# Turning the logits in 32x32 blocks on VectorE, and one product for each group statistic

**Profile.** One profiled execution on the slowest core, in us unless ns is written; L12 is line 12 of the kernel. 1 busy time (PEld: TensorE's weight loads), 2 busy tenths in 40 slices (PEclk: granted clock), 3 DMA queues, 4 the chain that ended last, 5 costly groups with the idle time before them and its releaser, 6 DMA issues.

```text
span 491.6 us, 8889 instructions
## 1 busy us (share of the span) xinstructions
PE 465.9 (95%) x3664; PEld 216.2 (44%) x3664; DVE 257.4 (52%) x681; ACT 202.8 (41%) x403; POOL 25.1 (5%) x37
## 2 busy tenths in 40 slices
PE   5998899989999999999999999999999999789995
PEld 2353353534453445433553456344534454235431
DVE  6757551576167627564557536762565045923321
ACT  1043554356334544374436444554246343612100
POOL 1000000100010001000100001000100000000000
PEclk9999799999999999999999999999999999979999
DMA  8901860189039914693449523980329141501144
GB/s 227 211 0 40 174 131 28 50 183 203 28 93 206 231 38 117 146 241 87 113 90 258 131 62 86 250 195 22 101 50 206 47 118 27 136 10 44 45 113 102
DMA packets 51860, 57.02 MB, mean 116 GB/s; under 512 B 5686, under 2 KB 42444, under 8 KB 50892
## 3 DMA queue, kind: packets, MB, share of 16 engines
q1 hardware_dynamic: 51820, 56.45, 49.1%
HBM read 17.95 MB, written 16.78 MB: 71 GB/s over the span
## 4 chain that ended last, share of the span: by engine, by line
PE 85%; DVE 6%; ACT 3%; SPq 2%; DMA 2%; issue 1%; POOL 0%; ACTq 0%; POOLq 0%
PE conv_ps L440 33%; PE wide L518 12%; PE mats L538 6%; PE wide L507 6%; PE wide L573 5%; PE conv_ps L643 4%; PE wide L492 4%; PE mats L556 3%; PE wide L528 2%; ACT raw L1117 2%; PE mats L544 2%; DVE band L897 2%; PE cols L450 2%; DVE bn L932 1%; DMA xin<-x 1%; PE mats L462 1%
## 5 line engine op out<-in xcount | busy, mean ns | idle before, releaser
L440 PE MATMUL conv_ps<-band,conv_w 128*64 128x512 f32 x768 | 181.5, 602 | 1.6 <-DVE x L776 1.4
L440 PEld LDWEIGHTS conv_ps<-band,conv_w 128*64 128x64 f32 x768 | 48.3, 135 | 85.5 <-issue 74.7
L776 DVE SCALAR_TENSOR_TENSOR x<-conv_ps,x 128x512 f32<-128x512 f32 x64 | 43.9, 686 | 57.7 <-PE conv_ps L440 57.1
L1117 ACT ACTIVATE raw<-wide,neg_max 128x512 f32<-128x512 f32 x64 | 43.1, 685 | 58.6 <-PE wide L507 58.6
L1047 ACT ACTIVATE band<-x,neg_mr,rstd 64x4096 f32<-64x4096 f32 x15 | 57.0, 3803 | 21.6 <-PE conv_ps L440 13.0
L1134 ACT ACTIVATE x<-wide,mean_x 128x512 f32<-128x512 f32 x64 | 39.5, 686 | 58.9 <-PE wide L573 58.8
L518 PE MATMUL wide<-band,weight_sb 128*64 128x462 f32 (+1 forms) x192 | 59.2, 773 | 3.8 <-DVE band L897 3.8
L932 DVE BATCH_NORM_STATS2 bn<-x 128x6 f32<-128x512 f32 x64 | 40.1, 682 | 33.8 <-ACT x L1134 33.8
L884 DVE TENSOR_SCALAR_CACHE_REDUCE raw<-wide 128x512 f32<-128x512 f32 x64 | 40.4, 688 | 9.5 <-PE wide L492 9.4
L803 DVE BATCH_NORM_STATS2 bn<-xin 128x6 f32<-128x512 f32 x64 | 38.9, 678 | 2.9 <-DMA xin<-x 2.9
L964 DVE COPY sums<-cols 128x2 f32<-128x2 f32 x8 | 1.3, 159 | 63.9 <-PE cols L687 63.9
(11 more groups left out here) (107 smaller groups left out, 376.6 us busy)
## 6 DMA issues: line engine op xcount, KB each, us to landing
out<-x SPq DMA_DIRECT2D x128, 128.0 KB, 2.4
band<-band SPq DMA_DIRECT2D x29, 503.8 KB, 6.1
xin<-x SPq DMA_DIRECT2D x28, 512.0 KB, 8.5
kT<-kT SPq DMA_DIRECT2D x14, 196.0 KB
kT<-kT_ends SPq DMA_DIRECT2D x14, 196.0 KB
xin<-x SPq DMA_DIRECT2D x8, 192.0 KB, 4.4
weight_sb<-weights SPq DMA_DIRECT2D x1, 816.5 KB, 7.5
xin<-x SPq DMA_DIRECT2D x4, 128.0 KB, 5.4
```

What stands on the lines that cost most here:

```text
L440: mm = nc.tensor.matmul(conv_ps[64 * h:64 * h + 64, c % CONV_BANKS, :], conv_w[slot][:, h, kw, :], band[slot][h][:, PPC * c:PPC * (c + 1), ...
L776: V.scalar_tensor_tensor(y, conv_ps[:, c % CONV_BANKS, :].rearrange("p (g w) -> p g w", w=W), 0.0, y, ALU.max, ALU.add).then_inc(y_out, 1)
L1117: A.activation(logits[:, r, i, :, IC * h:IC * (h + 1)], turned_in[:, i], ACT.Exp, bias=neg_max[:, i:i + 1], accum_out=part[:, i, n:n + 1]) ...
```

**Old kernel.**

| what | value |
|---|---|
| time before, median of 3 | 494.23 us (493.82 to 495.84) |
| profiled execution: its time, its span | 493.74 us, 491.6 us |
| TensorE busy | 465.9 us, 95% |
| VectorE busy | 257.4 us, 52% |
| ScalarE busy | 202.8 us, 41% |
| mean granted TensorE clock | 0.986 |
| chain that ended last, by engine | TensorE 85%, VectorE 6%, ScalarE 3% |
| first logit product of an image to that of the next, full steps | 208.93 to 261.29 us: 52.4 us |

**Reference program.**

```python
xn = gn(x)                                   # per image and channel: mean, variance over 128x128
phi1 = softmax(conv1x1(xn, w_phi).reshape(b, -1)).reshape(b, c, n)     # n = h * w / 2
g1 = softmax(conv1x1(xn, w_g).reshape(b, -1)).reshape(b, c, n)         # softmax over the whole image
theta = conv1x1(xn, w_theta).reshape(b, c, n)
att = einsum('bcn,bdn->bcd', g1, phi1)       # 32 x 32 per image
x = x + conv1x1(einsum('bcd,bdn->bcn', att, theta).reshape(b, ic, h, w), w_mask)

xn = gn(x)
q, k = split(conv3x3(xn, w_qk, stride=3))    # 42 x 42 each, divided by their L2 norms
attn = 5 x 5 shifts of q against k           # 32 x 32 x 5 x 5 per image
ak = conv(attn, weight);  ak = ak / norm(ak)
x = x + relu(conv3x3(xn, weight + ak * temperature))    # a kernel of its own for each image
```

**Patch.** Two things are changed, and the order of the work with them. The logits are no longer turned 128x128 by TensorE into PSUM, from where ScalarE took them; VectorE turns them from SBUF to SBUF, each 32x32 block in its place, in four pieces, and ScalarE takes the exponentials there in place. The attention product takes its operands in the new layout. Each group statistic comes from one product: beside a partition's own mean and variance, its mean stands in the one of four columns that belongs to its block of 32 partitions (`own_block`), so that VectorE gets the four block means and the mean variance at once. The convolution units, the two halves of the strided convolution, the apply rounds, the statistics of the next image and the finished chunks are put in another order. `own_block` is four columns of constants, 1 where p // 32 is the column. Declarations and semaphores are left out below.

```diff
-        raw = sb("raw", [P, 2, 4, BANK])
+        raw = sb("raw", [P, PIECES + 1, 2 * BANK])
...
-        logits = raw[:].rearrange("p s m e -> p s (m e)").rearrange("p s (i n b) -> p s i n b", i=2, b=HALVES * IC)
+        logits = raw[:, 0:PIECES].rearrange("p n (i e) -> p n i e", i=2)
+        sq_junk = raw[:, PIECES, 0:QB * QSET]
...
-            def column_mean(rhs, dst, after, b, done):
+            def column_mean(i, after, b, done):
                 pe.wait_ge(after, per(b, 1, 1))
-                nc.tensor.matmul(dst, const("average"), rhs, start=True, stop=True).then_inc(done, 1)
+                nc.tensor.matmul(ps_own, const("average"), own[i][:], start=True, stop=True).then_inc(done, 1)
...
-            def turn_logits(t, i):
-                s, h = i // 2, i % 2
-                if i == 0:
-                    pe.wait_ge(logit_out, per(t, CHUNKS, CHUNKS))
-                if i >= 2:
-                    pe.wait_ge(exp_done, per(t, 2 * PIECES, 2 * i - 2))
-                for m in range(2):
-                    for g in range(PPC):
-                        mm = nc.tensor.transpose(wide[:, 2 * (i % 2) + m, g * P:(g + 1) * P],
-                                                 raw[:, s, 2 * m + h, g * P:(g + 1) * P], ident)
-                mm.then_inc(logit_turned, 1)
-            def strided_conv(b, slot):
-                await_band(b)
-                for u in range(2):
+            def strided_conv(b, slot, runs=(0, 1)):
+                if 0 in runs:
+                    await_band(b)
+                for u in runs:
                     for kw in range(3):
...
             def attend(t):
-                for r in range(PARITIES):
-                    pe.wait_ge(exp_done, per(t, 2 * PIECES, 4 * r + 4))
-                    for i in range(8):
-                        for u in range(2):
-                            pairs = slice(4 * i + 2 * u, 4 * i + 2 * u + 2)
-                            mm = nc.tensor.matmul(
-                                ps_att[64 * u:64 * u + 64, :], logits[:, r, 1, pairs, :], logits[:, r, 0, pairs, :],
-                                start=(r == 0 and i == 0), stop=(r == 1 and i == 7))
+                for n in range(PIECES):
+                    pe.wait_ge(exp_done, per(t, 2 * PIECES, 2 * n + 2))
+                    for a in range(8):
+                        here = logits[:, n, :, 64 * a:64 * a + 64]
+                        mm = nc.tensor.matmul(ps_att[64 * (a % 2):64 * (a % 2) + 64, :], here[:, 1], here[:, 0],
+                                              start=(n == 0 and a < 2), stop=(n == PIECES - 1 and a >= 6))
                 mm.then_inc(att_done, 1)
...
-                column_mean(own[0][:, 0:1], ps_mean, x_own, 0, x_mean)
-                keep_warm(1)
-                column_mean(spread[0][:], ps_var, x_spread, 0, x_var)
+                column_mean(0, x_own, 0, x_mean)
...
                     nc.tensor.transpose(ps_maxT, mx2[:], ident).then_inc(max_turned, 1)
-                    turn_logits(t, 0)
+                fill(1)
+                idle(1)
+                if first:
                     pe.wait_ge(max_across, per(t, 1, 1))
...
                                      ).then_inc(max_spread, 1)
-                    turn_logits(t, 1)
-                fill(3)
-                idle(2)
-                if first:
-                    turn_logits(t, 2)
-                    turn_logits(t, 3)
-                fill(2 if first else 5)
-                idle(1)
-                def make_qk():
+                fill(8)
+                idle(7)
+                if first:
+                    attend(t)
+                if kern:
                     if first:
-                        pe.wait_ge(exp_done, per(t, 2 * PIECES, 3 * PIECES // 2))
-                    strided_conv(k, 1 - slot)
-                if kern and conv:
-                    make_qk()
-                if first:
-                    attend(t)
-                if kern and not conv:
-                    make_qk()
-                idle(1)
-                if kern:
-                    pe.wait_ge(qk_out, per(k, 2, 2))
-                    turn(k, (0, 1), range(QB))
+                        pe.wait_ge(logit_out, per(t, CHUNKS, CHUNKS))
+                    strided_conv(k, 1 - slot, (0,))
                 if first:
...
                                      ).then_inc(den_done, 1)
-                fill(2)
-                idle(1)
+                if kern:
+                    strided_conv(k, 1 - slot, (1,))
                 if not kern:
                     pe.wait_ge(weights_in, 16)
+                    idle(1)
                 if first:
...
                 if ahead:
-                    column_mean(own[0][:, 0:1], ps_mean, x_own, t + 1, x_mean)
+                    column_mean(0, x_own, t + 1, x_mean)
+                fill(2)
+                if kern:
+                    pe.wait_ge(qk_out, per(k, 2, 2))
+                    turn(k, (0, 1), range(QB))
+                if first:
+                    pe.wait_ge(y1_out, per(t, 1, 1))
+                    nc.tensor.matmul(ps_z, weight("theta", 64), y1_sb[:], start=True, stop=True
+                                     ).then_inc(z_done, 1)
+                fill(1)
                 fill(1)
...
                     turn(k, (2,), (-2, -1, QB, QB + 1))
-                if first:
-                    pe.wait_ge(y1_out, per(t, 1, 1))
-                    nc.tensor.matmul(ps_z, weight("theta", 64), y1_sb[:], start=True, stop=True
-                                     ).then_inc(z_done, 1)
-                if ahead:
-                    column_mean(spread[0][:], ps_var, x_spread, t + 1, x_var)
-                fill(2)
-                if kern:
+                    fill(1)
                     if ahead:
...
                     idle(3)
+                if kern and first:
+                    next(applied, None)
+                    next(applied, None)
+                    fill(1)
+                if kern:
                     pe.wait_ge(k_shifted, per(k, 128, 128))
...
                         pe.wait_ge(knrm_max, per(k, 1, 1))
-                    column_mean(own[1][:, 0:1], ps_mean, y_own, t, y_mean)
+                    column_mean(1, y_own, t, y_mean)
                 fill(2)
...
                     place_kernel(k)
-                if first:
-                    column_mean(spread[1][:], ps_var, y_spread, t, y_var)
                 fill(CHUNKS * K)
...
             def own_stats(i, link, own_done):
-                V.memset(spread[i][:], 0.0)
-                link(V.bn_aggr(own[i][:], bn[i][:]))
-                V.tensor_copy(spread[i][:], own[i][:, 1:2]).then_inc(own_done, 1)
-            def mean_offset(i, b, link, mean_done, mean_at, spread_done):
+                link(V.bn_aggr(own[i][:, 4:6], bn[i][:]))
+                V.tensor_scalar(own[i][:, 0:4], const("own_block"), own[i][:, 4:5], None, ALU.mult
+                                ).then_inc(own_done, 1)
+            def moments(i, b, link, mean_done, mean_at, vareps_done):
                 dve.wait_ge(mean_done, per(b, 1, 1))
-                link(V.tensor_copy(mean_at[:], ps_mean))
-                link(V.tensor_tensor(offs[i][:], own[i][:, 0:1], mean_at[:], ALU.subtract))
-                V.scalar_tensor_tensor(spread[i][:], offs[i][:], offs[i][:], own[i][:, 1:2],
-                                       ALU.mult, ALU.add).then_inc(spread_done, 1)
-            def variance(i, b, var_done, vareps_done):
-                dve.wait_ge(var_done, per(b, 1, 1))
-                V.tensor_scalar(vareps[i][:], ps_var, EPS_GN, None, ALU.add).then_inc(vareps_done, 1)
+                V.tensor_copy(mean_at[:], ps_own[:, 4:5])
+                link(V.tensor_scalar(offs[i][:], ps_own[:, 0:4], 4.0, ps_own[:, 4:5], ALU.mult, ALU.subtract))
+                link(V.scalar_tensor_tensor(offs_sq[i][:], offs[i][:], 0.25, offs[i][:], ALU.mult, ALU.mult,
+                                            accum_out=offs_sum[i][:]))
+                V.tensor_scalar(vareps[i][:], ps_own[:, 5:6], EPS_GN, offs_sum[i][:], ALU.add, ALU.add
+                                ).then_inc(vareps_done, 1)
...
+                dve.wait_ge(consts_in, 16)
                 x_link = x_stats_own(0, ins)
-                mean_offset(0, 0, x_link, x_mean, mean_x[0], x_spread)
-                variance(0, 0, x_var, x_vareps)
+                moments(0, 0, x_link, x_mean, mean_x[0], x_vareps)
                 x_stats_end(0, 0, x_link, range(XPIECES))
...
-                        V.tensor_scalar(raw[:, (n % 4) // 2, 2 * (n // 4) + n % 2, :], wide[:, n % 4, :], 0.0, None,
+                        V.tensor_scalar(raw[:, 1 + n // 2, BANK * (n % 2):BANK * (n % 2) + BANK], wide[:, n % 4, :], 0.0, None,
                                         ALU.add, ALU.max, accum_out=mx[:, n:n + 1]).then_inc(logit_out, 1)
...
+                def turn_logits(n):
+                    if first:
+                        if n:
+                            dve.wait_ge(logit_turned, per(t, PIECES, n))
```

(60 more changed lines are left out.)

**Effect.** Change in run time: +0.73%.

The changed kernel takes 497.24 us (median of 5 runs, 496.43 to 497.8) against 493.82 us of the kernel before in the same comparison: a ratio of 1.0073, 95% interval 1.0044 to 1.0103. It is slower, by 3.4 us. One of the eight later runs with two apply rounds put back took 501.3 us at a lower granted clock; it counts in the median given there, but not in the ratio.

A forecast was written before the change was run, and what follows sets the result against it. The prediction took TensorE's queue to bound the six full steps, whose terms cancel to about zero, and latency to bound the first two steps and setup, giving 2.5 us: 494.2 - 2.5, about 491.7 us, range 484 to 499.

The forecast's parts named there:

- TensorE's queue sets the time: In the six full steps, 52.4 us each, the chain of waits runs through TensorE without a gap.
- what leaves it, 4.25 us: Per full step, logit transposes and two one-column products leave TensorE's queue; 4.25 us counts in full unless waits open.
- 3.8 us of transposes: The 32 logit transposes of an image leave TensorE's queue, 3.8 us of the chain in a full step.
- the sum: Per full step: -4.25 + 2.9 + 0.9 + 0.4, about zero; 2.5 us gained in the first two steps and setup.
- two one-column products: Two products leave TensorE's queue in each full step, about 0.45 us by the same chain.
- 2.9 us idle at the end of a step: After the correlation, next logits start some 7.05 us later with only 4.15 us of TensorE work: 2.9 us idle.
- 0.9 us behind the apply rounds: In each full step, four apply rounds in a row outrun ScalarE's evictions, costing about 0.9 us.
- 0.4 us behind the logits: In each full step, the convolution and second logits wait about 0.4 us for weights and banks.
- about zero a full step: In each full step, the 4.25 us gain and the 2.9, 0.9 and 0.4 us of waits cancel to about zero.
- The first two steps and the setup: These hang on latency; shorter statistics and exponentials without a turn between them give about 2.5 us.
- The strongest way to slower: Block transposes take 2.2 us, exponentials end 4.4 us later, some 2 us open in six steps: about 504 us.

The follow-up runs named there:

- both edits: The changed kernel with the third and fourth apply round put back around the correlations and two convolution units kept for the step's end: 489.91 us, ratio 0.9922.

**Why the prediction was wrong.**

The prediction was 491.7 us (484 to 499), 2.5 us faster; measured were 497.24 us, 3.4 us slower. The time lies in the range, but on the other side of the kernel before.

**The main cause.** TensorE's clock falls from 2.4 to 1.2 GHz behind idle time that the new order opens at the end of the steps. The convolution is cut into 24 units of 0.93 us, which fill TensorE's waits, and the new order issues all but two of them before the correlation of q and k is through. Behind the correlation lies a chain of small operations on ScalarE, VectorE and GpSimd (scaling, last statistics, norm, kernel) which TensorE can only wait for, and almost nothing is left to fill it. With products that nobody reads in these waits, and nothing else changed, the kernel takes 491.52 us: 5.7 us less, and faster than before the change. With two convolution units a step moved back to that place, which fills the wait with work that is needed, it takes 485.14 us, 12.1 us less than with the change as it stands and 1.7% less than before it.

**"TensorE's queue sets the time, and what leaves it, 4.25 us, counts in full."** This fits for the 3.8 us of transposes, though no run takes them out alone: VectorE's pieces took 1.23 us where 1.1 was estimated, TensorE waits for none of them, and with the waits below the sum comes out at an unchanged step. For the two one-column products, 0.45 us, it failed: with these alone taken out of the kernel before, undisturbed full steps took 52.28 us instead of 52.36, as the chain at the end of a step then set the time. The Trainium skill, "VectorE: DVE Perf Modes", section "The three transpose paths", says that VectorE turns 32x32 blocks only and writes to SBUF, while TensorE's transposes end in PSUM. The trace agrees: the new transposes go from `raw` to `raw`, both in SBUF, and the old ones went to `wide`, in PSUM.

**"2.9 us idle at the end of a step, 0.9 us behind the apply rounds, 0.4 us behind the logits; about zero a full step."** Right within what the trace resolves. The forecast had 7.05 us from the end of the correlation to the next image's logits. Its stated terms (6.15 us of chain before, 0.69 more for a finished chunk, 0.35 less for an earlier start) come to 6.49 us; the other 0.56 us, for what lies between the finished kernel and the logits, is not named. The changed kernel takes 258.97 - 252.25 = 6.72 us, 6.26 to the finished kernel and 0.46 behind it, with 4.2 us of work in it, so 2.5 us idle. The four apply rounds (the products that add the attention's result to the image) stretch to 4.7 us from 3.9, so 0.8 us. The second block of logits takes 1.69 us instead of 1.13 and the convolution waits 0.15 us for its weights, so 0.7 us. An undisturbed full step takes 52.36 us before and 52.3 after.

**"The first two steps and the setup give about 2.5 us."** The profiled execution shows 1.9 us (the first full step starts at 101.81 instead of 103.70 us), but one execution does not resolve it: in the kernel with the two units moved back, which does the same work up to there, it starts at 103.19 us. The one-product statistics alone, in the old order, brought it to 101.21 us; that the exponentials without a turn give anything there is not shown.

**What failed: the sum had no term for the clock, and none for the last full step and what follows.** From the first logits of step 7 to the end the changed kernel takes 130.3 us, not 124.9. With the clock held up by the unread products that stretch is 126.8 us (490.3 - 363.55). So about 3.5 of the 5.3 us are clock and 1.9 are order.

- The clock: the lower clock behind the idle time makes twelve convolution instructions at the start of step 7 take 4.49 us instead of 2.80, and twelve on the path at its end 5.25 us instead of 2.8. The other two falls cost 0.9 and 1.0 us in two full steps (53.21 and 53.35 us against 52.31).
- The order: the correlation of step 7 ends 46.2 us after its first logits, not 41.6, because units and a round now stand before it. Some 1.1 us of these 4.6 are the clock again; with the unread products it is 45.1 us. No next image follows whose logits could start earlier in return. The part from there to the start of the last strided convolution takes 24.2 us after 24.1, although the clock is low in it; so it gives back some of what the order had cost, and 1.9 us stay.

With the clock held up the kernel comes to 491.52 us, next to the forecast of 491.7. That is in part luck: it holds the 1.9 us of the last step that the sum lacked, and its five full steps took 260.9 us where the sum had them unchanged at 263.0.

**The clock.** The forecast had the 2.9 us of idle time in the sum at its own length only. TensorE was at 2.4 GHz, with short waits in the apply rounds (busy for 1.39 of the 2 us from 242 us on) and none in the correlation. It then waited 0.84, 0.26 and 1.32 us with small products and two convolution units between, and the next rows show 1.2 GHz for about 3.5 us. The Trainium skill, "TensorE: Matmul & The Clock Gate", section "HAM oscillation — how this bites in real kernels", describes a kernel in which TensorE waits between bursts of products and starts the next burst at the lower clock. The trace agrees at four of six ends of a step, with 4.44 us in one of them for work that takes 2.80; at the other two the clock stayed up. Why it fell behind some and not behind others stays open.

**"The strongest way to slower: a block transpose takes 2.2 us."** It took 1.23 us. The way that came true started from what the sum itself held: it had the idle time, and not what idle time brings with it.

Two later expectations missed as well. Putting the last two apply rounds back among and behind the correlations was to give 10 us and gave 1.6 (495.65 us), which is not clear of the noise. With the two units moved too, the kernel was to take 470 to 477 us and took 489.91, 4.8 us more than with the units alone. The rounds ahead of the correlation cover the eight transfers that shift k. With the rounds put back TensorE waits 5.7 us for those in six steps, and with both edits 13.1 us.

**What to carry to other kernels.**

When work is taken off the engine that sets the time, look next for the serial chain which that work used to cover: filler spent early is missing where the chain lies, and 1.9 us of filler a step, moved back, was worth 12.1 us over the whole kernel here. Follow the sum to the very last step, where nothing comes after that could start earlier. Price an idle stretch of TensorE at its length and at the clock behind it, and before filler is moved away from a place, ask what transfers it covers there.

**What the runs showed of the hardware.**

- Behind three short waits of 0.84, 0.26 and 1.32 us the granted clock fell from 2.4 to 1.2 GHz at the end of four of the six steps that hold them; at the end of the other two (207 and 312 us) the same waits were followed by no fall. With products in two of the waits (0.70 and 1.11 us), which left 0.21, 0.27 and 0.36 us idle, it fell behind none.
- Products that nobody reads, put into those waits, made the kernel 5.7 us faster.
- VectorE's transpose of 32x32 blocks took 1.234 us for 128x1024 fp32, against 0.81 us for its normalisation of as many elements from SBUF to SBUF (24.8 us for 32), and 0.69 us for 512 from PSUM.
- Eight transfers from SBUF to SBUF, issued one after the other on one queue, took 0.53 to 0.86 us each to issue, and the last landed 2.13 us after its issue began.
